# Masks of six attention phases: integer products on GpSimd in place of additive products on TensorE

### What does this kernel compute?

```python
# layers 0 and 1
scores = einsum('bhqd,bhkd->bhqk', qh, kh) / sqrt(8)
scores = where(mask[:, None] == 0, -1e9, scores)
attn = softmax(scores, axis=-1)
x = x + tanh(g_xattn[l]) * (concat_heads(attn @ vh) @ Wo)
x = x + tanh(g_ffn[l]) * experts(layernorm(x))     # top 2 of 8 experts
```

### What was edited?

For phases 2 to 7 (`capping(n)`) the additive mask products are gone. Instead GpSimd multiplies the bits of the probabilities, read as 32-bit integers, by `cap`, a tile of 0 or 1, two products of 128x512 a step. To keep the all-masked rows right, VectorE opens them in the mask of the maximum (`open_empty_rows`), TensorE counts the masked keys of each query (`count_keys`), and VectorE marks the empty columns, adds them to `cap` and zeroes those columns of the query stack (`take_q_stack`, which replaces ScalarE's copy). The products with the values, the turn of the sums and what follows come a step later, and three masks are made earlier. A few small operations compare an integer product by one with its input and add the difference to a constant.

```diff
-        mask_steps = {(0, 0): 1, (1, 2): 2, (1, 7): 3, (2, 2): 4, (2, 7): 5, (3, 2): 6, (4, 2): 7}
+        mask_steps = {(0, 0): 1, (1, 2): 2, (1, 7): 3, (2, 0): 4, (3, 0): 5, (4, 0): 6, (5, 0): 7}
+        def capping(n):
+            return LAG <= n < 2 * LANES
+        def late(n):
+            return capping(n) or capping(n - 1)
+        def late_end(n):
+            return capping(n)
# GpSimd
+                def cap_probs(n, s):
+                    k = STEPS * n + s
+                    pool.wait_ge(exp_done, k + 1)
+                    if s == 0:
+                        pool.wait_ge(cap_made, n - LAG + 1)
+                    for j in range(2):
+                        p = probs[:, k % PROBS, j, :, :].bitcast(I32)
+                        last = pool.tensor_tensor(p, p, cap[:, :, :], ALU.mult)
+                    last.then_inc(capped, 1)
+                        if a is not None and capping(a) and s >= 2:
+                            cap_probs(a, s - 2)
                         if slot == 0 and s == 6:
                             make_decay()
+                            pool.wait_ge(unit_made, 2)
+                            pool.tensor_tensor(kept, x[0][:, 0, 0:EXPERTS].bitcast(I32), unit, ALU.mult).then_inc(bits_kept, 1)
# TensorE
-                    for j in range(2):
-                        score_bias(mm, sexp[:, j, :], b, layer)
+                    if not open_bank:
+                        for j in range(2):
+                            score_bias(mm, sexp[:, j, :], b, layer)
+                    if capping(n):
+                        pe.wait_ge(capped, caps_before(n) + 2 * g + 2)
+                    else:
+                        pe.wait_ge(exp_done, STEPS * n + 2 * g + 2)
+                def count_keys(n):
...
+                    for t in range(TT):
+                        last = mm(count_bank(n), ones_b[:, :], mask[n % LANES][1][:, t, :], start=(t == 0), stop=(t == TT - 1))
-                    if prev is not None and s == 0:
+                    if prev is not None and s == 0 + late_end(prev):
                         times_v(prev, GROUPS - 1)
-                    if a is not None and s in (4, 6):
-                        times_v(a, s // 2 - 2)
-                    if a is not None and s == 7:
+                    if a is not None and s - late(a) in (4, 6):
+                        times_v(a, (s - late(a)) // 2 - 2)
+                    if a is not None and s == 7 + late(a):
                         turn_sums(a, 0)
# ScalarE
-                        if a is not None and s == 3 + HH // 2:
+                        if a is not None and s == 3 + HH // 2 + late(a):
                             copy_sums(a, 0)
-                        if nxt is not None and s == STEPS + 1:
+                        if nxt is not None and s == STEPS + 1 and not capping(nxt):
                             copy_q_stack(nxt)
# VectorE
+                def open_empty_rows(n):
...
+                    dve.tensor_reduce(empty_rows[:, :], m[:, :, :], AX, ALU.max).then_inc(empty_found, 1)
+                    dve.wait_ge(empty_found, n - LAG + 1)
+                    dve.tensor_tensor(m[:, :, :], m[:, :, :], empty_rows[:, :].unsqueeze(2).broadcast_to([P, TT, S]),
+                                      ALU.subtract).then_inc(empty_opened, 1)
+                def mark_empty(n):
...
+                    dve.tensor_scalar(empty_cols[:, :], count_bank(n), -(S - 0.5) * BIG, None, ALU.is_lt)\
+                       .then_inc(empty_marked, 1)
+                def make_cap(n):
...
+                    dve.scalar_tensor_tensor(out=cap[:, :, :], in0=mask[n % LANES][1][:, :, :], scalar=0.0,
+                                             in1=empty_cols[:, :].unsqueeze(1).broadcast_to([P, TT, S]),
+                                             op0=ALU.is_equal, op1=ALU.add).then_inc(cap_made, 1)
+                def take_q_stack(n):
...
+                    dve.scalar_tensor_tensor(out=q_stack[:, :, :], in0=empty_cols[:, :].unsqueeze(1).broadcast_to([P, GROUPS, S]),
+                                             scalar=0.0, in1=smax[:, :, :].rearrange("p a (c n) -> p (a c) n", n=S),
+                                             op0=ALU.is_equal, op1=ALU.mult).then_inc(q_ready, 1)
+                        if slot == 1 and s == 0:
+                            dve.wait_ge(bits_kept, 1)
+                            dve.tensor_tensor(kept, kept, x[0][:, 0, 0:EXPERTS].bitcast(I32), ALU.bitwise_xor)\
+                               .then_inc(bits_compared, 1)
+                            dve.wait_ge(bits_compared, 1)
+                            dve.tensor_copy(moved, kept).then_inc(bits_moved, 1)
+                            dve.wait_ge(bits_moved, 1)
+                            dve.wait_ge(const_made, 1 + EXPERTS)
+                            dve.tensor_tensor(iota8[:, :], iota8[:, :], moved, ALU.add).then_inc(bits_added, 1)
+                            dve.wait_ge(bits_added, 1)
+                        if nxt is not None and s == 7 and capping(nxt):
+                            open_empty_rows(nxt)
```

More of the change, by code:

```diff
@@ L119, in flamingo_layers @@
         ident_b = sb("ident_b", [P, P], BF16)
+        ones_b = sb("ones_b", [P, P], BF16)
+        cap = sb("cap", [P, TT, S], I32)
+        empty_cols = sb("empty_cols", [P, S])
+        empty_rows = sb("empty_rows", [P, TT])
+        kept = cap[:, 0, 0:EXPERTS]
+        unit = cap[:, 1, 0:EXPERTS]
+        moved = empty_cols[:, 0:EXPERTS]
         spread_two = {"q": sb("spread_q_high", [P, GROUPS, P], F32R), "k": sb("spread_k_high", [P, GROUPS, P], F32R)}
@@ L233, in flamingo_layers @@
         mask_made, stored = sem("mask_made"), sem("stored")
+        keys_counted, empty_marked, cap_made, capped = sem("keys_counted"), sem("empty_marked"), sem("cap_made"), sem("capped")
+        unit_made, bits_kept, bits_compared, bits_moved, bits_added = (
+            sem("unit_made"), sem("bits_kept"), sem("bits_compared"), sem("bits_moved"), sem("bits_added"))
+        empty_found, empty_opened = sem("empty_found"), sem("empty_opened")
         k_proj, v_proj, q_proj = sem("k_proj"), sem("v_proj"), sem("q_proj")
@@ L291, in x_ready, with caps_before, count_bank @@
             return (x_loaded[n % LANES], 16) if n < LANES and kind == 0 else (x_new[n % LANES], 2 * (n // LANES) + kind)
-        mask_steps = {(0, 0): 1, (1, 2): 2, (1, 7): 3, (2, 2): 4, (2, 7): 5, (3, 2): 6, (4, 2): 7}
+        mask_steps = {(0, 0): 1, (1, 2): 2, (1, 7): 3, (2, 0): 4, (3, 0): 5, (4, 0): 6, (5, 0): 7}
+        def capping(n):
+            return LAG <= n < 2 * LANES
+        def caps_before(n):
+            return sum(STEPS for m in range(n) if capping(m))
+        def late(n):
+            return capping(n) or capping(n - 1)
+        def late_end(n):
+            return capping(n)
+        def count_bank(n):
+            return ybank[:, 0:S] if filling(n - 1) else ybank[:, S:2 * S]
         def masks_for(n):
@@ L513, in _ @@
                 pool.tensor_copy(ident_b[:, :], ident[:, :]).then_inc(ident_made, 1)
+                pool.memset(ones_b[:, :], 1.0).then_inc(ident_made, 1)
                 for e in range(EXPERTS):
@@ L536, in _ @@
                             pool.wait_ge(bo_scaled, 3)
-                        if a is not None and s == 6:
-                            residual_with_bias(a)
                         if s == 5 and nxt is not None:
@@ L542, in _ @@
                             rstd(fn, prev)
+                        if a is not None and capping(a) and s >= 2:
+                            cap_probs(a, s - 2)
+                        if a is not None and s == 6:
+                            residual_with_bias(a)
                         if slot == 0 and s == 6:
                             make_decay()
+                            pool.wait_ge(unit_made, 2)
+                            pool.tensor_tensor(kept, x[0][:, 0, 0:EXPERTS].bitcast(I32), unit, ALU.mult).then_inc(bits_kept, 1)
             @block.tensor
@@ L642, in exp_scores @@
                     pe.wait_ge(ident_made, 4)
+                    open_bank = capping(n)
                     if layer < 2:
@@ L655, in exp_scores @@
                             last = mm(sexp[:, j, t * S:(t + 1) * S], k_stack[strip(h), n % 2, h // GH, t * P:(t + 1) * P],
-                                      qm_stack[strip(h), h // GH % 2, :], start=False, stop=(t == TT - 1),
+                                      qm_stack[strip(h), h // GH % 2, :], start=open_bank and t == 0, stop=(t == TT - 1),
                                       skip_group_check=True)
@@ L662, in times_v @@
                     layer = n // LANES
-                    pe.wait_ge(exp_done, STEPS * n + 2 * g + 2)
+                    if capping(n):
+                        pe.wait_ge(capped, caps_before(n) + 2 * g + 2)
+                    else:
+                        pe.wait_ge(exp_done, STEPS * n + 2 * g + 2)
                     if g == 0:
@@ L747, in down @@
```

(72 more changed lines are left out.)

### What did one profiled run look like?

The page is one execution under the profiler, slowest core; times in us unless marked ns, Lnnn a source line. Parts: engine busy times, 40 slices in busy tenths (PEclk is TensorE's granted clock), DMA queues, the critical chain, the costliest instruction groups (busy, mean ns, idle before and its releaser), DMA issues.

```text
span 794.5 us, 17744 instructions
## 1 busy us (share of the span) xinstructions
PE 738.6 (93%) x6288; PEld 606.0 (76%) x6320; DVE 521.3 (66%) x2338; ACT 398.3 (50%) x739; POOL 104.1 (13%) x166
## 2 busy tenths in 40 slices
PE   4888999999999999999999998898999999999997
PEld 3454877878878788787888886666666788897987
DVE  6687666666577665755556559898989865654232
ACT  1444445454445667677676753433342454555443
POOL 6496132020000000000010100000000001000000
PEclk9778999999999999999999999999999999999999
DMA  5626401000001140000000001100000000000000
GB/s 158 194 67 167 109 28 54 2 2 1 2 2 41 54 120 2 2 1 1 1 2 1 2 2 41 40 1 2 1 2 1 1 2 1 8 2 9 1 8 7
DMA packets 22294, 22.70 MB, mean 29 GB/s; under 512 B 3248, under 2 KB 16064, under 8 KB 22208
## 3 DMA queue, kind: packets, MB, share of 16 engines
q1 hardware_dynamic: 22208, 21.57, 9.8%
HBM read 21.04 MB, written 0.52 MB: 27 GB/s over the span
## 4 chain that ended last, share of the span: by engine, by line
PE 81%; DVE 10%; issue 4%; ACT 3%; SPq 0%; DMA 0%; ACTq 0%; DVEq 0%
PE ybank L550 25%; PE hbank L550 22%; PE smax L550 13%; PE sexp L550 11%; PE cbank L550 7%; DVE smax L1095 2%; PE cbank L685 2%; DVE qm_stack L1115 1%; DVE acc L1250 1%; ACT probs L905 1%; DVE q_lo L1036 1%; DVE up_lo L1121 1%; DVE row_max L1095 1%; DVE gelu_t L1230 1%; PE smax L569 0%
## 5 line engine op out<-in xcount | busy, mean ns | idle before, releaser
L905 ACT ACTIVATE probs<-sexp 128x1024 f32<-128x1024 f32 x96 | 98.4, 1025 | 118.4 <-PE sexp L550 118.0
L943 ACT ACTIVATE hidden<-hbank,hid_bias 128x256 f32<-128x256 f32 x256 | 100.5, 475 | 75.4 <-PE hbank L550 75.2
L550 PE MATMUL ybank<-down_a,hidden 128*128 128x128 f32 x1024 | 129.4, 279 | 1.6 <-DVE acc L1250 1.6
L550 PEld LDWEIGHTS ybank<-down_a,hidden 128*128 128x128 f32 x1024 | 119.3, 192 | 8.1 <-issue 2.3
L1095 DVE CUSTOM_DVE_ANT_0 smax<-smax,mask 128x256 f32<-128x256 f32 x224 | 88.2, 455 | 53.1 <-PE smax L550 47.9
L550 PE MATMUL hbank<-normed_hi,up_hi 128*128 128x256 f32 x384 | 116.3, 303 | 1.4 <-ACT hidden L943 1.3
L550 PE MATMUL hbank<-normed_lo,up_hi 128*128 128x256 f32 x384 | 107.8, 281 | 0.0
L550 PE MATMUL hbank<-normed_hi,up_lo 128*128 128x256 f32 x384 | 107.7, 281 | 0.0
L1250 DVE SCALAR_TENSOR_TENSOR acc<-ybank,gate_use,acc 128x128 f32<-128x128 f32 x224 | 67.9, 345 | 50.6 <-PE ybank L550 50.2
L550 PEld LDWEIGHTS hbank<-normed_hi,up_hi 128*128 128x128 f32 x384 | 72.4, 189 | 9.3 <-issue 6.6
L550 PE MATMUL smax<-k_stack,q_stack 32*128 32x256 f32 x480 | 61.3, 329 | 18.6 <-DVE qm_stack L1115 14.0
(11 more groups left out here) (204 smaller groups left out, 1289.8 us busy)
## 6 DMA issues: line engine op xcount, KB each, us to landing
up_in<-in_up_w SPq DMA_DIRECT2D x24, 256.0 KB, 2.6
pre_act<-in_mask SPq DMA_DIRECT2D x16, 256.0 KB, 2.9
glu_w<-in_glu_w SPq DMA_DIRECT2D x3, 512.0 KB, 5.6
x<-in_x SPq DMA_DIRECT2D x4, 128.0 KB, 4.1
ctx_t<-in_ctx_t SPq DMA_DIRECT2D x4, 128.0 KB, 4.0
out<-x SPq DMA_DIRECT2D x4, 128.0 KB, 1.8
wk<-in_wk SPq DMA_DIRECT2D x4, 64.0 KB, 2.8
wv<-in_wv SPq DMA_DIRECT2D x4, 64.0 KB, 2.6
```

Of the source, the lines that this page charges most:

```text
L550: return nc.tensor.matmul(o, lhs, rhs, **kw)
L905: last = act.activation(probs[:, k % PROBS, :, :, :].rearrange("p j t n -> p (j t n)"), sexp[:, :, :].rearrange("p j n -> p (j n)"), ACT.Exp)
L943: last = act.activation(hidden[:, done % 2, 2 * u + c, :], hbank[:, u, c * S:(c + 1) * S], func, bias=hid_bias[layer][:, e, 2 * u + c:2 * ...
```

### What were the times without the change?

| | |
|---|---|
| median of three runs | 799.37 us (799.29 to 799.38) |
| profiled execution | 796.2 us, span 794.5 us |
| TensorE products / weight loads busy | 738.6 us (93%) / 606.0 us (76%) |
| VectorE busy | 521.3 us (66%) |
| ScalarE busy | 398.3 us (50%) |
| GpSimd busy | 104.1 us (13%) |
| chain that ended last | TensorE 81%, VectorE 10%, issue 4%, ScalarE 3% |
| exponentials of 128x1024 | 96, 1025 ns each |

### What happened to the run time?

Run time went up by 3.6%.

| | before | after |
|---|---|---|
| median | 799.38 us (799.29 to 799.79) | 827.82 us (825.4 to 830.61) |
| profiled execution / span | 796.2 / 794.5 us | 825.4 / 823.6 us |
| ratio | 1 | 1.0356, 95% interval 1.0322 to 1.039 |

The kernel is 28.4 us slower. These are lines of the page after: busy times, the chain by engine, and GpSimd's new group.

A forecast was written before the change was run, and what follows sets the result against it. It took TensorE to set the pace in slots 2 to 7 and VectorE in slot 1. 799.4 + 14 lost - 11 gained = 802 us, taken as 801, range 794 to 809.

The forecast's parts named there:

- VectorE waits in slot 1 until GpSimd is through with the decay constants, 14 us lost: Slot 1, step 0: VectorE waits for GpSimd's small product, reached at 63.1 us, instead of going on at 49.02; 14 us lost.
- 1 us for the empty rows: Slot 1, VectorE: finding the empty rows adds 1 us, counted within the 14 us lost.
- GpSimd's products take about 1.27 us each and leave room: Each masked step: GpSimd's two products take 2.5 us of over 4 us; the values' products come a step later.
- Six of eight mask pairs a slot are on the path, 2.9 us a slot, over 17 us before what is given back: Slots 2 to 7, TensorE: removing the mask pairs gains 0.48 us in each of six middle steps, 2.9 us a slot.
- Where one slot passes to the next, the turn of the sums behind ScalarE's copy costs 0.4 us a slot and VectorE's start 0.5 us: Each slot's seam and start: 0.4 us for the seam, 0.5 us for VectorE also writing the query stack, deducted from the gain.
- If the integer product were twice as slow, GpSimd would bound the slots: GpSimd's masking products: at twice the float sum's time they would bound the slots and the time would pass 810 us.

### Why was the prediction wrong?

The forecast was 801 us (794 to 809), slower by a trifle: 14 us lost in slot 1 against 11 us gained in slots 2 to 7, where the mask products leave TensorE. The kernel took 827.8 us against 799.4.

The main cause, with the number that shows it: the change makes VectorE wait, in two ways. GpSimd's long integer products hold VectorE's small operations within SBUF, worth 13.0 us (816.2 us with whole products, 803.1 us with products of 8 of 512 columns and the rest the same, in both with the small product moved ahead). And in slot 1 VectorE waits for a small product that stands behind GpSimd's decay constants in GpSimd's program, worth 11.7 us (827.8 to 816.2 us with the product moved ahead of them) or 12.1 us (the wait alone added to the kernel before). Together they are 24.7 of the 39.4 us that the change lost: 28.4 us net, and the 11.0 us that the kernel before gains when only its mask products of these phases are left out.

- *VectorE waits in slot 1 until GpSimd is through with the decay constants, 14 us lost.* Right in mechanism, somewhat too large: the wait was 12.0 us in the kernel after, and alone it cost 12.1 us. What followed in slots 1 and 2 was booked at 1 us for the empty rows, and it came to more; see the account below.
- *GpSimd's products take about 1.27 us each and leave room.* They took 1.32 us, and GpSimd was idle for 159 us in front of them. The forecast asked only whether GpSimd keeps up. This is the step that failed: it took busy time on an idle engine as free, and the products cost 13.0 us through VectorE. VectorE's splits of the row maxima, 8 elements a partition, went from 176 and 175 ns to 419 and 706 ns in the mean, and TensorE turns the maxima only after them. The Trainium skill, page "SBUF — State Buffer", section "SBUF: two separate sides", says that VectorE and GpSimd share a pair of ports, that whichever starts first has it for its whole instruction, and that an operation of VectorE with two SBUF inputs (against one of GpSimd that reads SBUF), or in a mode with two ports, is blocked meanwhile. The trace agrees: in slot 3 the split with two SBUF inputs took 1.19 us and ended within 0.1 us of the end of GpSimd's second product, while VectorE's sum that reads PSUM kept its 424 ns. The split with one input took 0.73 us and ended with the first product; no row shows whether it ran in a mode with two ports. The trace of the kernel before already had such a meeting, with an operation of two tiles in GpSimd's decay constants (ends at 57.00 and 57.04 us):

```profile
56.27 0.73 POOL L470 TENSOR_TENSOR hidden<-key_rows,normed_hi 128x256 f32<-128x256 f32 x1
...
56.52 0.52 DVE L1106 TENSOR_SCALAR max_parts<-row_max 128x8 fp32r<-128x8 f32 x1
```

- *Six of eight mask pairs a slot are on the path, 2.9 us a slot, over 17 us before what is given back.* Mis-sized: with the pairs alone taken out of it the kernel before got only 11.0 us faster. In a step that turns the maxima the pair covered the 0.6 us for which TensorE must wait for VectorE's sum; there both kernels took 1.28 us. Of the eight pairs of slot 3 three gave 0.42 to 0.53 us, near the 0.48 us forecast for each of six, and the other five 0.3 us together.
- *Where one slot passes to the next, the turn of the sums behind ScalarE's copy costs 0.4 us a slot and VectorE's start 0.5 us.* Near in sum, for the later order: with the values' products and the turn of the sums back at their old steps (and the small product ahead) the kernel took 5.1 us less, 0.9 us a slot. The single waits of TensorE were larger than booked, 5.1 us for ScalarE's copy of the sums and 5.4 us for VectorE's first maximum of a slot (0.9 us a slot each), but when they went others grew in their place. VectorE's new write of the query stack (1.2 us) stayed in that run, so its own cost is not in the 5.1 us; only the cover came back, products with the values while VectorE worked up to that maximum (at the start of slot 4 a wait of 0.15 us was left, against 0.84 us in the kernel after).
- *If the integer product were twice as slow, GpSimd would bound the slots.* It did not come to that; the time passed 810 us by another way.

Added up, as if the parts did not act on each other: 799.4, less 11.0 for the pairs, plus 11.7 for the wait and 13.0 for the held operations, is 813.1 us. Of the 14.7 us that are left to 827.8, 5.1 us are the later order, and 9.6 us stay open: no run isolated them. Much of this seems to lie early. In the profiled executions the normalisation's square roots of slots 1 and 2 came 36.3 us apart in the kernel before without its pairs (69.25 and 105.57 us) and 44.1 us apart in the changed kernel with the small product ahead and products of 8 columns (68.60 and 112.65 us), 7.7 us more. TensorE was there at half clock (1.2 GHz) until about 78 us instead of about 66, and VectorE had new work (0.68 and 0.72 us for the empty rows, 0.42 us for the empty columns, 1.22 us for the query stack, 0.68 us for `cap`). Half clock is the nearer cause, as the kernel before with only the wait added has none of this work and needed 43.9 us for the same stretch (36.7 us in the kernel before), with TensorE at half clock until about 86 us. But no run changed the clock alone, and why it stayed low longer without the wait is not shown. Leaving out the comparison of the integer product gave 813.6 against 816.2 us with overlapping times, so its part stays open too.

### What carries over to other kernels?

Before work is moved to an idle GpSimd, list VectorE's operations on the critical chain whose inputs lie in SBUF: each may be held until the GpSimd instruction that it meets ends, however small it is. A product of TensorE that sits between a result and VectorE's answer to it may be free cover; read from the chain of waits what would stand bare in its place. And look where a new one-time wait falls in the other engine's program: a product of 0.2 us behind GpSimd's decay constants cost 12 us.

### What did the hardware show?

- A two-input product of 128x512 32-bit integers takes 1.32 us on GpSimd, the float sum of that size 1.27 us.
- The hold lasted to the end of GpSimd's product: 0.18 us of VectorE work took 1.19 us. VectorE's statistics of the normalisation, one SBUF input each, kept 280 ns where they ran beside a long product.
- GpSimd seems to be held in turn: an operation on 128x256 that took 0.92 us in the kernel after, where VectorE stood still, took 1.44 us in the kernel before, where VectorE began an operation on two SBUF tiles of 128x512 within 0.1 us of it.
- The clock also fell far behind the start of the kernel. At the start of slot 5 of the kernel after, TensorE had been 3.31 of 5 us busy and then ran partly at 1.2 GHz. In the chain the 16 products with `down_a` there took 2.59 us, against 1.98 us elsewhere. These are the stretches (stretch, length, busy us of PE, PEld, DVE, ACT and POOL with their instructions, granted clock, DMA share, GB/s):

```profile
250.00:255.00 5.00, 3.31 (x26) 2.97 (x26) 4.73 (x27) 1.20 (x2) 2.78 (x2) 0.93 0.02 5
255.00:260.00 5.00, 4.45 (x34) 3.59 (x32) 1.82 (x10) 1.79 (x3) 0.00 (x0) 0.73 0.00 0
```
